# Scan phase: the drive of 4 of 16 states on POOL with its decay in PSUM, one drive of 1024 columns on DVE, C rows by broadcast transfers, rows moved directly

## The edit

POOL makes the drives of states 3, 7, 11 and 15 of each chunk from du and a row B that a transfer has spread over SBUF, three states ahead, and ScalarE puts the decays of those states into PSUM. For the other 12 states DVE makes both halves of the drive by one instruction, in place over row B in PSUM. Rows B and C of a chunk go to DRAM once (ScalarE copies them out of PSUM first), and every row C, and B of the four states, comes back by a transfer with a broadcast source into 4 (2) buffers. TensorE's C matmuls and ScalarE's C copies go. A finished chunk goes from outbuf to the image rows directly, one transfer for each image row, where a store and two loads through DRAM did it.

```diff
@@ -30,6 +30,22 @@
     DECAYS = 3
+    C_ROWS = 4
+    POOL_STATES = (3, 7, 11, 15)
+    POOL_LEAD = 3
+    UNITS = CHUNKS * STATES
+    def pooled(s):
+        return s % STATES in POOL_STATES
+    def pooled_before(s):
+        k, n = divmod(s, STATES)
+        return k * len(POOL_STATES) + sum(p < n for p in POOL_STATES)
+    def driven_before(s):
+        return s - pooled_before(s)
+    DRIVEN = [s for s in range(UNITS) if not pooled(s)]
...
@@ -74,13 +92,13 @@
-        b_ps, c_ps, drive_ps = ps("b", [128, 2, T]), ps("c", [128, T]), ps("drive", [128, T])
+        slots = ps("slots", [128, 2, DT, T])
         front_ps = ps("front", [128, 2, T])
         weights_in, taps_in, consts_in = sem("weights_in"), sem("taps_in"), sem("consts_in")
         halo_made, setup_ps = sem("halo_made"), sem("setup_ps")
         setup_act, setup_dve = sem("setup_act"), sem("setup_dve")
-        x_loaded, stored = sem("x_loaded"), [sem("stored_even"), sem("stored_odd")]
+        x_loaded = sem("x_loaded")
         later_in, rows_in = sem("later_in"), sem("rows_in")
...
@@ -121,6 +141,14 @@
             pass
+        ROWS = T // SIDE
+        STORE_AT, ROWS_AT, ROWS_STEP = 10, 10, 3
+        def send_row(engine, k, half, row):
+            h = half * SIDE + k * ROWS + row
+            engine.dma_start(image_rows[h:h + 1, :, :],
+                             outbuf[half * SIDE:(half + 1) * SIDE, row * SIDE:(row + 1) * SIDE]).then_inc(rows_in, 16)
...
@@ -139,22 +167,49 @@
-            def read_rows(k):
-                sp.wait_ge(stored[k % 2], 16 * (k // 2 + 1))
-                rows = T // SIDE
-                for half in range(2):
-                    src = out[0, half * SIDE:(half + 1) * SIDE, k * T:(k + 1) * T].rearrange("c (h w) -> h c w", w=SIDE)
-                    sp.dma_start(image_rows[half * SIDE + k * rows:half * SIDE + (k + 1) * rows, :, :],
-                                 src).then_inc(rows_in, 16)
-            for k in range(CHUNKS):
-                sp.wait_ge(out_ready, k + 1)
-                sp.dma_start(out[0, :, k * T:(k + 1) * T], outbuf[:, :]).then_inc(stored[k % 2], 16)
-                if k:
-                    read_rows(k - 1)
-            read_rows(CHUNKS - 1)
-            sp.wait_ge(rows_in, 16 * 2 * CHUNKS)
+            def store_rows(k):
+                sp.wait_ge(bc_copied, k + 1)
+                sp.dma_start(bc_dram[k % 2, :, :], bc_rows_sb[:, :]).then_inc(bc_stored, 16)
+            def load_c(u):
+                k, n = divmod(u, STATES)
+                if n == 0:
+                    sp.wait_ge(bc_stored, 16 * (k + 1))
+                if u >= C_ROWS:
+                    sp.wait_ge(weighted_ready, (u - C_ROWS + 1) * DT)
+                sp.dma_start(c_sb[:, u % C_ROWS, :], bc_dram[k % 2, STATES + n:STATES + n + 1, :]
+                             .broadcast_to([128, T])).then_inc(c_loaded[u % C_ROWS], 16)
+            def load_b(u):
+                k, n = divmod(u, STATES)
+                p = pooled_before(u)
+                sp.wait_ge(bc_stored, 16 * (k + 1))
+                if p >= 2:
+                    sp.wait_ge(pool_drive_ready, (p - 1) * DT)
+                sp.dma_start(b_sb[:, p % 2, :], bc_dram[k % 2, n:n + 1, :].broadcast_to([128, T])).then_inc(b_loaded[p % 2], 16)
+            store_rows(0)
+            for u in range(UNITS):
+                k, n = divmod(u, STATES)
+                if u == 0:
+                    for ahead in range(2):
+                        if pooled(ahead):
+                            load_b(ahead)
+                if u + 2 < UNITS and pooled(u + 2):
+                    load_b(u + 2)
+                load_c(u)
+                if n == STORE_AT and k + 1 < CHUNKS:
+                    store_rows(k + 1)
+                if n >= ROWS_AT and k:
+                    if n == ROWS_AT:
+                        sp.wait_ge(out_ready, k)
+                    first = (n - ROWS_AT) * ROWS_STEP
+                    for i in range(first, min(first + ROWS_STEP, 2 * ROWS)):
+                        send_row(sp, k - 1, i % 2, i // 2)
+            sp.wait_ge(out_ready, CHUNKS)
+            for row in range(ROWS):
+                send_row(sp, CHUNKS - 1, 0, row)
+            sp.wait_ge(rows_in, 16 * 2 * ROWS * CHUNKS)
             sp.wait_ge(later_in, 16 * len(later_loads))
...
@@ -180,17 +235,34 @@
+            def drive(u):
+                p, k = pooled_before(u), u // STATES
+                pool.wait_ge(b_loaded[p % 2], 16 * (p // 2 + 1))
+                pool.wait_ge(du_ready, (k + 1) * DT)
+                for dt in range(DT):
+                    if p >= 2:
+                        pool.wait_ge(scanned, (u - len(POOL_STATES)) * DT)
+                    pool.tensor_tensor(pool_drive[:, p % 2, dt, :], du[:, k % 2, dt, :], b_sb[:, p % 2, :],
+                                       ALU.mult).then_inc(pool_drive_ready, 1)
+            for u in range(POOL_LEAD):
+                if pooled(u):
+                    drive(u)
             def body(b, c, first, last):
                 for par in range(2):
                     k = b * CHUNKS + c + par
                     for n in range(STATES):
                         s = k * STATES + n
                         for dt in range(DT):
-                            pool.wait_ge(c_ready, s + 3)
-                            pool.wait_ge(summed, s * DT + dt + 1)
-                            pool.wait_ge(scanned, s * DT + dt + 5)
-                            pool.tensor_tensor(weighted[:, n % 2, dt, :], states[:, dt, n, :], c_sb[:, n % 2, :],
+                            pool.wait_ge(c_loaded[s % C_ROWS], 16 * (s // C_ROWS + 1))
+                            if s >= 2:
+                                pool.wait_ge(summed, (s - 2) * DT + dt + 1)
+                            pool.wait_ge(scanned, s * DT + dt + 1)
+                            pool.tensor_tensor(weighted[:, n % 2, dt, :], states[:, dt, n, :], c_sb[:, s % C_ROWS, :],
                                                ALU.mult).then_inc(weighted_ready, 1)
+                        if s + POOL_LEAD < UNITS and pooled(s + POOL_LEAD):
+                            drive(s + POOL_LEAD)
                         if n == DELTA_AT and not (last and par == 1):
...
@@ -227,6 +299,8 @@
                 act.activation(bc_parts[:, par, :], front_ps[0:DTR, 0, :], ACT.Copy).then_inc(high_ready, 1)
+                act.wait_ge(bc_stored, 16 * k)
+                act.activation(bc_rows_sb[:, :], front_ps[0:BC, 0, :], ACT.Copy).then_inc(bc_copied, 1)
                 act.activation(rank_rows[DTR:DTR + RANK, :], front_ps[DTR:DTR + RANK, 0, :], ACT.Copy).then_inc(rank_ready, 1)
...
@@ -255,15 +329,17 @@
                     act.wait_ge(delta_ready, k * DT + dt + 1)
-                    if s >= DECAYS:
-                        act.wait_ge(scanned, (s - DECAYS + 2) * DT + dt + 1)
-                    act.activation(decay[:, s % DECAYS, dt, :], delta[:, k % 2, dt, :], ACT.Exp,
+                    if pooled(s):
+                        if s >= 2:
+                            act.wait_ge(scanned, (s - 1) * DT)
+                        target = slots[:, s % 2, dt, :]
+                    else:
+                        d = driven_before(s)
+                        if d >= DECAYS:
+                            act.wait_ge(scanned, DRIVEN[d - DECAYS] * DT + dt + 1)
+                        target = decay[:, d % DECAYS, dt, :]
+                    act.activation(target, delta[:, k % 2, dt, :], ACT.Exp,
                                    scale=A_sb[:, dt, n:n + 1]).then_inc(decay_ready, 1)
-            def take_c_row(s):
-                act.wait_ge(c_filled, s + 1)
-                act.wait_ge(weighted_ready, s * DT + 2)
-                act.activation(c_sb[:, s % 2, :], c_ps[:, :], ACT.Copy).then_inc(c_ready, 1)
...
@@ -371,18 +442,14 @@
                 s = k * STATES + n
-                if n == 0:
-                    pe.wait_ge(parts_ready, k + 1)
-                    pe.wait_ge(low_ready, k + 1)
-                pe.wait_ge(scanned, s * DT + 2)
-                pe.matmul(b_ps[:, n % 2, :], pick[:, n, :], bc_parts[:, par, :], start=True, stop=True).then_inc(b_filled, 1)
-            def c_row(k, par, n):
-                s = k * STATES + n
-                pe.wait_ge(c_ready, s + 2)
-                pe.matmul(c_ps[:, :], pick[:, STATES + n, :], bc_parts[:, par, :], start=True,
-                          stop=True).then_inc(c_filled, 1)
+                if pooled(s):
+                    return
+                pe.wait_ge(parts_ready, k + 1)
+                pe.wait_ge(low_ready, k + 1)
+                if s >= 2:
+                    pe.wait_ge(scanned, (s - 1) * DT)
+                pe.matmul(slots[:, s % 2, DT - 1, :], pick[:, n, :], bc_parts[:, par, :], start=True,
+                          stop=True).then_inc(b_filled, 1)
...
@@ -521,22 +586,25 @@
                             dve.wait_ge(carried, b * (CHUNKS + 1) + c + par + 1)
-                        dve.wait_ge(b_filled, s + 1)
```

(67 more changed lines are left out.)

## The program it belongs to

```python
u = jnp.einsum('oc,bchw->bohw', proj_w, x).reshape(b, c, L).transpose(0, 2, 1)
xz = u @ in_proj_w.T                       # xs, zg
xc = silu(conv(xs) + conv_b)
x_dbl = xc @ x_proj_w.T                    # dt_r, Bm, Cm
delta = jax.nn.softplus(dt_r @ dt_proj_w.T + dt_proj_b)
A = -jnp.exp(A_log)
def step(hprev, inp):
    dt_t, B_t, C_t, x_t = inp
    dA = jnp.exp(dt_t[:, :, None] * A)
    hn = dA * hprev + (dt_t * x_t)[:, :, None] * B_t[:, None, :]
    y = jnp.einsum('bdn,bn->bd', hn, C_t)
    return (hn, y)
y = ys.transpose(1, 0, 2) + xc * D
y = y * silu(zg)
out = y @ out_proj_w.T                     # transposed back, plus x
```

## Baseline

| | us |
|---|---|
| median of 3 runs | 1277.54 (1272.33 to 1289.04) |
| profiled execution, its own time | 1268.27 |
| its span on the slowest core | 1266.4 |
| DVE busy in the span | 1040.4 (82%) |
| POOL busy in the span | 432.6 (34%) |

### Its profile

How to read it: one execution, slowest core, us unless ns; L and a number is a source line. 1 busy time by engine, 2 the same in 40 slices (tenths; PEclk the granted TensorE clock), 3 DMA queues, 4 the chain that set the end, 5 groups by cost and what they waited for, 6 DMA issues and landing times. The chain is left out here.

```text
span 1266.4 us, 17641 instructions; the slowest of 8 cores (1261.9 to 1266.4 us)
## 1 busy us (share of the span) xinstructions
PE 1069.9 (84%) x6270; PEld 549.8 (43%) x6270; DVE 1040.4 (82%) x1159; ACT 776.9 (61%) x1316; POOL 432.6 (34%) x370
## 2 busy tenths in 40 slices
PE   6888888787978786756999699877779999999997
PEld 2333333232333332215888344443245555555553
DVE  0999999999999999963555689734789999999991
ACT  5765667575748474513555113531439999999997
POOL 0576667676766767640000011101630000000000
PEclk9988989998989898997999788879889999999999
DMA  4000001010101010103323800000230000000000
GB/s 111 1 0 9 0 1 17 1 17 1 17 0 18 0 18 0 17 14 48 43 35 41 221 17 0 0 1 0 61 90 1 2 10 1 2 10 2 10 2 9
DMA packets 36896, 26.81 MB, mean 21 GB/s; under 512 B 30075, under 2 KB 32840, under 8 KB 36168
## 3 DMA queue, kind: packets, MB, share of 16 engines
q1 hardware_dynamic: 36808, 25.68, 10.2%
HBM read 15.71 MB, written 5.24 MB: 17 GB/s over the span
## 5 line engine op out<-in xcount | busy, mean ns | idle before, releaser
L192 POOL TENSOR_TENSOR mb_weighted<-mb_states,mb_c_row 128x512 f32<-128x512 f32 x256 | 326.0, 1292 | 164.5 <-DVE mb_states L538 108.6
L1742 DVE TENSOR_REDUCE at_unit_max<-at_shared 128x1 f32<-128x1024 f32 x256 | 294.7, 1215 | 11.0 <-PE at_shared L1622 10.4
L394 PE MATMUL mb_y<-mb_weighted,mb_ident 128*128 128x512 f32 x512 | 272.5, 654 | 21.2 <-DVE mb_skip L486 18.8
L1541 ACT ACTIVATE at_probs<-at_scores 128x512 f16<-128x512 f32 x512 | 274.8, 606 | 18.1 <-PE at_scores L1650 11.4
L260 ACT ACTIVATE mb_decay<-mb_delta,mb_A 128x512 f32<-128x512 f32 x256 | 177.3, 718 | 70.1 <-DVE mb_states L538 68.0
L1650 PE MATMUL at_scores<-at_q_stack,at_k_stack 97*128 97x512 f16 x512 | 184.2, 382 | 0.1
L538 DVE TENSOR_TENSOR_SCAN mb_states<-mb_decay,mb_carry,mb_drive 128x512 f32<-128x512 f32 x128 | 163.1, 1274 | 0.2
L538 DVE TENSOR_TENSOR_SCAN mb_states<-mb_decay,mb_carry,mb_b 128x512 f32<-128x512 f32 x128 | 160.6, 1255 | 0.0
L1661 PEld LDWEIGHTS at_out<-at_v_stack,at_probs 128*128 128x128 f16 x2048 | 115.5, 97 | 101.2 <-ACT at_probs L1541 31.0
L394 PEld LDWEIGHTS mb_y<-mb_weighted,mb_ident 128*128 128x128 f32 x512 | 105.3, 208 | 123.7 <-issue 65.0
L1622 PE MATMUL at_shared<-at_k_stack,at_q_stack 96*128 96x512 f16 x512 | 155.5, 386 | 3.5 <-DVE at_unit_max L1742 2.6
(11 more groups left out here) (213 smaller groups left out, 1334.8 us busy)
## 6 DMA issues: line engine op xcount, KB each, us to landing
at_k_stack<-at_k_parts SPq DMA_DIRECT2D x24, 128.0 KB, 2.3
x<-mb_outbuf SPq DMA_DIRECT2D x8, 256.0 KB, 2.6
image<-x SPq DMA_DIRECT2D x16, 128.0 KB
x<-fr_outbuf SPq DMA_DIRECT2D x16, 128.0 KB, 2.2
dk_xpad<-x SPq DMA_DIRECT2D x16, 128.0 KB
ak_sin<-in_sin_table SPq DMA_DIRECT2D x1, 2048.0 KB, 9.8
ak_cos<-in_cos_table SPq DMA_DIRECT2D x1, 2048.0 KB, 15.7
mb_x<-in_x SPq DMA_DIRECT2D x1, 1792.0 KB, 9.9
```

The source lines that it names most:

```text
L192: pool.tensor_tensor(weighted[:, n % 2, dt, :], states[:, dt, n, :], c_sb[:, n % 2, :], ALU.mult).then_inc(weighted_ready, 1)
L394: pe.matmul(y_ps[:, dt, :], ident_sb[:, :], weighted[:, n % 2, dt, :], start=n == 0, stop=n == STATES - 1).then_inc(summed, 1)
L1541: last = act.activation(probs[:, g % PROBS, j * T:(j + 1) * T], bank, ACT.Exp)
L1742: dve.tensor_reduce(unit_max[:, blk % 2, q_tile, span:span + 1], shared[:, bank, :], AX.X, ALU.max).then_inc(freed[bank], 1)
```

## Measured

The kernel now needs 2.5% less time.

The changed kernel took 1241.79 us (median of 6 runs, 1239.20 to 1262.82) against 1279.07 (6 runs): ratio 0.9748, 95% interval 0.9708 to 0.9788. The profiled execution took 1242.07 us.

A forecast was written before the change was run, and what follows sets the result against it. DVE, busy 137.59 of 140 us, was taken to pace the first phase's scan. Drives moved or merged save 53 us, stalls add 13: 1277.5 - 53 + 13 = about 1238 us, range 1220 to 1264.

The forecast's parts named there:

- four of 16 drives taken off DVE: First-phase scan: DVE makes no drive for 4 of 16 states, saving 4 x 1.34 = 5.4 us a chunk.
- one input of each scan in PSUM: Scans keep their price with one operand in PSUM; with both in SBUF, DVE's du product costs 1330 ns, not 690.
- Merged drive: Scan, other 12 states: two drives become one of 1024 columns, saving an estimated 0.1 us each, 1.2 us a chunk.
- Stalls of DVE: Scan: 13 us added for stalls from POOL's backlog through TensorE's queue and from ScalarE's late decays.
- Such a stall: Around a chunk's start, POOL's backlog of four products reaches DVE through TensorE's queue: sums stand ahead of the next B row.
- The forecast's other stall: Scan: ScalarE's decays for PSUM must wait for the scan two states back; part of the 13 us.
- POOL's load: Scan, each chunk: 44 POOL instructions of 1.253 us are 55.1 us against DVE's new 58.9; POOL is 94% full.
- the moving of the last rows: End of the first phase: its time changes by about nothing.
- The feared slow case: Scan: broadcasts share a queue with row moves, C comes late, POOL waits 67 us in all: about 1290; slower 0.08.

## Looking back

### Why the time fell as forecast, and where the forecast was wrong

The forecast was 1238 us (1220 to 1264); measured were 1241.8. The main mechanism was right and some terms were not; that the total fits so closely is in part luck.

- Main cause: four of 16 drives taken off DVE, the engine that paces the scan. The forecast had 1.34 us for each, 43 us in all. With these drives given back to DVE, their decays in SBUF, and the rest of the change kept, the scan went from 494.8 to 527.6 us, of 531.1 before the change: 32.8 of the 36.3 us that the scan gained (medians over the cores) come from them, net of what they cost elsewhere.
- The forecast kept one input of each scan in PSUM and said that this matters; rightly. With the decays of POOL's four states in SBUF the kernel took 1279.7 us and the scan 537 us, longer than with no drives on POOL at all (527.6): the 64 scans with both inputs in SBUF went from 1259 to 1766 ns and POOL's products from 1305 to 1520.
- Merged drive, one DVE instruction of 1024 columns for two of 512: mis-sized. The forecast took 0.1 us a state, 9.6 us in all. On core 3 the mean from drive to scan is 1.318 us, against 1.326 before the change and 1.330 in the changed kernel with two drives again, so about 1 us in all; merged drive and C transfers together are worth 3.5 us of scan. The forecast had named the reason, that the first scan now waits for the whole drive, but gave it too little.
- Stalls of DVE: 13 us were allowed, 9 were given back. About half (on core 3; 4.3 to 9.0 us from core to core) is B rows that come late behind sums and gate or projection matmuls in TensorE's order. Such a stall was forecast; on core 3 it came only in the first three chunks, where the granted clock is 0.76 to 0.88, and on two cores (9.0 us) in all chunks but the last. The other half was not forecast: a few DVE instructions outside the state loop got slower once POOL made drives (the subtraction of 32 partitions went from 779 to 1144 ns on this core, to 878 to 1157 over all). The forecast's other stall, DVE waiting for decays that ScalarE may only write late, did not occur. POOL's load was right: 55.5 us a chunk against 55.1.
- The forecast put the moving of the last rows at nothing ("the end of the phase changes by about nothing"). That was wrong: from the last output to the next phase took 14.5 us through DRAM and 7.4 by direct rows. The old kernel with the direct rows alone also needed only 7.5 to 8.1.
- Not foreseen: the filter phase, unchanged in code, begins at 1.2 GHz on every core, and on about half the cores it stays there for some 45 us, where in the kernel before 2.4 GHz was back within 20 us on all eight. It takes up to 17 us longer on those cores, and the slowest core sets the time. With seven matmuls, whose result nothing uses, in the wait before it this was gone and the kernel took 1226.7 us, where the unaltered one took 1242.2 on the same chip.
- The feared slow case, C rows late on a shared queue, did not occur: a transfer of row C lands in 3.9 us and POOL never waited for one.

Why the total fits all the same: the scan and the wait for the last rows gave 43 us (36.3 and 7.0), and 17 of them were lost again on the slowest core, so in the profiled executions the slowest core ended 26 us earlier (1240.2 against 1266.4). The medians fell by 37 us, and by 29 on the other chip. The forecast took its 40 us from a median of 1277.5; the execution that it was worked out from took 1268.3, and 40 less is 1228, where the changed kernel's profile has 1242. What the other executions of the kernel before spent beyond 1268 is not traced. So an unforeseen loss, an unforeseen gain of 7 us, terms that came out small and a high starting point nearly cancelled.

Two things stay open. The first is why a core keeps 1.2 GHz through 30 us of unbroken matmuls. The shorter wait alone does not bring it: three other kernels had the same wait of 7.2 to 8.1 us (the changed one with all drives on DVE, the one with the decays in SBUF, the old one with direct rows), and on none of their 24 cores did the clock stay low beyond 20 us. A lengthened wait was not tried. Not every late core is late for this: of the old kernel with direct rows six cores ended 6 to 16 us after the other two, with 2.4 GHz back within 20 us, and spent 4 to 9 us of that in attention (390 to 394 us instead of 385). On the chip of the filled wait the cores of the kernel before ended between 1260 and 1271 us in six of seven executions, with no second group, while the changed kernel's ended at 1221 to 1227 or at 1233 to 1242; on the other chip the old kernel's cores were spread from 1260 to 1281 and beyond.

The second is what makes the B rows late. That a low clock does is read from their coincidence, not shown: in chunk 4 on core 4 the six sums and four gate matmuls ahead of a B row took 5.5 and 2.3 us (granted clock 0.69 over 8 us), and DVE waited 1.2 us for that row; at the same place on core 3 they took 4.3 and 1.9 us (0.82), and DVE did not wait.

### What to carry to other kernels

Take work off the engine that paces a loop, and price it by the distance between starts, not by busy times: two drives of 690 ns cost 1.33 us, one of 1214 ns costs 1.32. Take the mean over many states, as single ones (1.34 and 1.31) said more than there was. When work moves to POOL, keep one input of each DVE instruction in PSUM. Compare stretches core by core: here over a third of the gain was lost on the slowest core in a phase that nobody had touched.

### What the runs showed of the hardware

- A scan of 512 columns with both inputs in SBUF takes 1766 ns beside a busy POOL, with one in PSUM 1259; a copy of 32 columns takes 273, 382 or 1074 ns in three kernels that differ in POOL's load and in where the decay lies.
- TensorE ran at 1.2 GHz (granted clock 0.50) for over 30 us while busy 30.00 of 30.00 us. With seven matmuls of 512 columns in the 7 us before that phase the granted clock was 1.00 from its start on all eight cores.
- Broadcast transfers of 256 KB, 20 a chunk (about 90 GB/s in all), landed in 3.9 us (row C) and 4.2 us (row B) beside the scan, and no instruction of POOL or DVE waited for one.
